# Fused attention and gated LoRA block: row sums in a new order, and the first layer norm's work divided anew

## The diff under test

- The order of the adds on VectorE: the diagonals come first and then the rest, in order of steps; the first is copied only where it stands alone, the second is added to it. Before, units with j over 0 began by adding step 1 to diagonal 0.
- VectorE does the first two adds of a unit and then normalises the unit behind it; before, it normalised a unit right behind the unit's own adds.
- The chains: steps 0, 4, 7 and diagonal 2, for 0, 4, 8 and diagonal 1. In the last unit step 7 is summed by TensorE. A merge is issued at its own step, and not behind diagonal 3.
- In `end_sums` each part waits for its own data; for j = 3 the part of `acc` goes ahead of the chain's.
- At the start: epsilon is added by ScalarE's bias; the low parts of wk and of half of wq move from VectorE to GpSimd; wq is loaded in two halves; some loads are reordered; the high part of wk is made ahead of the last tile's square root; the 20 warm-up matmuls become 12 ahead, 4 between the tiles' transposes and 6 behind them.

```diff
--- before.py
+++ after.py
@@ -48,7 +48,7 @@
 NEG = -3.0e38
 FULL = 1.0e30
 AHEAD = 2
-WARM_UP = 20
+WARM_UP, BETWEEN, BEHIND = 12, 4, 6
 PASSES = ((0, 0), (0, 1), (1, 0))
 
 
...
@@ -194,7 +195,12 @@
             return [0, d, d + 1, d + 2, d + 3] + list(range(1, d)) if j else list(range(TT))
 
         LAG = 3
-        SUMS = {0: "DDPD", 1: "CDDDDCDD", 2: "CDDDCDDDDCDD", 3: "CDDDCDDDCDDDDCDD"}
+        SUMS = {0: "DDPD", 1: "CDDDDDCD", 2: "CDDDCDDDDDCD", 3: "CDDDCDDCDDDDDDCD"}
+        LAST_SUMS = "CDDDCDDPDDDDDDCD"
+
+        def sums_of(u):
+            return SUMS[u % NB] if u < KV * NB - 1 else LAST_SUMS
+
         steps = [(h, j, i) for h in range(KV) for j in range(NB) for i in order(j)]
         NS = len(steps)
 
@@ -279,7 +285,7 @@
 
 
         def steps_with(u, letter):
-            return [k for k in range(NS) if unit(k) == u and SUMS[u % NB][steps[k][2]] == letter]
+            return [k for k in range(NS) if unit(k) == u and sums_of(u)[steps[k][2]] == letter]
 
         chains = {u: steps_with(u, "C") for u in range(KV * NB) if steps_with(u, "C")}
         on_pe = {u: steps_with(u, "P") for u in range(KV * NB)}
@@ -294,11 +300,10 @@
         add_order, adds, aa = [], {}, 0
         for u in range(KV * NB):
             own = [k for k in range(NS) if unit(k) == u and k not in chains.get(u, []) + on_pe[u]]
-            if u % NB:
-                own.sort(key=lambda k: (diag(k) != 0, steps[k][2] != 1, k))
+            own.sort(key=lambda k: (diag(k) < 0, k))
             add_order.append(own)
             for n, k in enumerate(own):
-                aa += n > 0 or u % NB == 0
+                aa += 1
                 adds[k] = aa + (n == 0)
         N_ADDS = aa
 
@@ -344,14 +349,17 @@
             for t in range(TT):
                 sp.dma_start(x_all[:, t, :], x_t[0, :, t, :]).then_inc(x0_loaded[t], 16)
             sp.dma_start(wk_raw, wk.rearrange("(c p) n -> p c n", p=P)).then_inc(S["wk_loaded"], 16)
-            sp.dma_start(wq_raw, wq.rearrange("(c p) n -> p c n", p=P)).then_inc(S["wq_loaded"], 16)
+            for half, done in enumerate(("wq_loaded", "wq_loaded1")):
+                sp.dma_start(wq_raw[:, half * C // 2:(half + 1) * C // 2, :],
+                             wq.rearrange("(c p) n -> p c n", p=P)[:, half * C // 2:(half + 1) * C // 2, :]
+                             ).then_inc(S[done], 16)
             sp.dma_start(wvag_raw, wvag.rearrange("(c p) n -> p c n", p=P)).then_inc(S["wvag_loaded"], 16)
+            sp.dma_start(lB_raw, loraB).then_inc(S["lB_loaded"], 16)
+            sp.dma_start(wT_raw, wT.rearrange("(c p) n -> p c n", p=P)).then_inc(S["wT_loaded"], 16)
+            sp.dma_start(x_all[:, TT:2 * TT, :], x_t[1]).then_inc(S["x1_loaded"], 16)
             for t in range(TT):
                 sp.dma_start(gateb_b[:, t, :], gate_b.broadcast_to((P, NE))).then_inc(S["gateb_loaded"], 16)
-            sp.dma_start(lB_raw, loraB).then_inc(S["lB_loaded"], 16)
-            sp.dma_start(wT_raw, wT.rearrange("(c p) n -> p c n", p=P)).then_inc(S["wT_loaded"], 16)
             sp.dma_start(bias_b[:, :], bias.broadcast_to((P, E))).then_inc(S["bias_loaded"], 16)
-            sp.dma_start(x_all[:, TT:2 * TT, :], x_t[1]).then_inc(S["x1_loaded"], 16)
             sp.dma_start(x_all[:, 2 * TT:3 * TT, :], x_t[2]).then_inc(S["x_loaded"], 16)
             sp.dma_start(wo_raw, wo.rearrange("(c p) n -> p c n", p=P)).then_inc(S["wo_loaded"], 16)
 
@@ -508,6 +516,12 @@
                 pool.tensor_tensor(parts[1][whole], raw, parts[0][whole].bitcast(F32), ALU.subtract
                                    ).then_inc(S[done], 1)
 
+            pool.wait_ge(S["wk_hi"], 1)
+            pool.tensor_tensor(wk_s[1][:, :, :], wk_raw, wk_s[0][:, :, :].bitcast(F32), ALU.subtract
+                               ).then_inc(S["wk_split"], 1)
+            pool.wait_ge(S["wq_hi"], 1)
+            pool.tensor_tensor(wq_s[1][:, 0:C // 2, :], wq_raw[:, 0:C // 2, :],
+                               wq_s[0][:, 0:C // 2, :].bitcast(F32), ALU.subtract).then_inc(S["wq_split0"], 1)
             split(wvag_raw, wvag_s, "wvag_loaded", 1, "wvag_split")
             split(lB_raw, lB_s, "lB_loaded", 2, "lB_split")
             pool.wait_ge(S["wT_hi"], 1)
@@ -574,11 +588,7 @@
                     pool.affine_select(out=p, in_=p, compare_op=ALU.is_ge, fill=0.0, base=0,
                                        pattern=[[0, G], [1, P]], channel_multiplier=-1
                                        ).then_inc(S["mask_done"], 1)
-                if diag(k) == TT - 1:
-                    for n in range(k - TT + 1, k):
-                        if n in merge_no:
-                            merge(n)
-                elif diag(k) < 0 and k in merge_no:
+                if k in merge_no:
                     merge(k)
 
 
@@ -593,16 +603,17 @@
         def _(act):
             a = nc.scalar.activation
             def deviation(n):
-                act.wait_ge(S["var_ready"], TT + n)
+                act.wait_ge(S["var_ready"], n)
                 a(std[:, :], meanvar[:, :, 1], ACT.Sqrt).then_inc(S["std_ready"], 1)
 
 
             for t in range(TT):
-                act.wait_ge(S["var_ready"], t + 1)
-                a(std[:, t:t + 1], meanvar[:, t, 1:2], ACT.Sqrt).then_inc(S["std_ready"], 1)
-
-            act.wait_ge(S["wk_loaded"], 16)
-            a(wk_s[0][:, :, :], wk_raw, ACT.Copy).then_inc(S["wk_hi"], 1)
+                if t == TT - 1:
+                    act.wait_ge(S["wk_loaded"], 16)
+                    a(wk_s[0][:, :, :], wk_raw, ACT.Copy).then_inc(S["wk_hi"], 1)
+                act.wait_ge(S["mean_made"], t + 1)
+                a(std[:, t:t + 1], meanvar[:, t, 1:2], ACT.Sqrt, bias=eps_b[:, :]).then_inc(S["std_ready"], 1)
+
             act.wait_ge(S["wq_loaded"], 16)
             a(wq_s[0][:, 0:C // 2, :], wq_raw[:, 0:C // 2, :], ACT.Copy).then_inc(S["wq_hi"], 1)
 
@@ -612,7 +623,7 @@
                     act.wait_ge(S["xT_done"], jb * C + c + 1)
                     a(xT[0][:, c, :], bank[4 + c], ACT.Copy).then_inc(S["xh_ready"], 1)
                 if first:
-
+                    act.wait_ge(S["wq_loaded1"], 16)
                     a(wq_s[0][:, C // 2:C, :], wq_raw[:, C // 2:C, :], ACT.Copy).then_inc(S["wq_hi"], 1)
                 act.wait_ge(S["k_done"], jb + 1)
                 if not first:
@@ -722,6 +733,9 @@
                 tiles = [(t, c) for t in range(TT) for c in range(C)]
                 for t, c in tiles if first else sorted(tiles, key=lambda tc: tc[1]):
                     if first and c == 0:
+                        if t:
+                            for _ in range(BETWEEN):
+                                mm_(bank[0][:, 0:P], ident[:, :], ident[:, :], start=True, stop=True)
                         pe.wait_ge(S["xn_ready"], t + 1)
                     last = nc.tensor.transpose(bank[4 + c][:, t * P:(t + 1) * P], xn[:, t, c * P:(c + 1) * P],
                                                ident[:, :])
...
@@ -795,6 +809,8 @@
             for _ in range(WARM_UP):
                 mm_(bank[0][:, 0:P], ident[:, :], ident[:, :], start=True, stop=True)
             transposes(0, True)
+            for _ in range(BEHIND):
+                mm_(bank[0][:, 0:P], ident[:, :], ident[:, :], start=True, stop=True)
             stage_a(0, True)
             with pe.Fori(1, NB - 1) as jb:
                 stage_a(jb, False)
@@ -891,19 +907,19 @@
 
                 u = unit(k)
                 ring_free("unit", u)
-                if u in chains:
-                    pe.wait_ge(S["merged"], 16 * merges_to[u])
-                begun = False
-                for n in chains.get(u, [])[:1] + on_pe[u]:
-                    p, c0 = held(n)
+                parts = [(held(n), first_q(n), None) for n in on_pe[u]]
+                own = ((acc[u % 2], 0), 0, (S["added"], adds[add_order[u][-1]]))
+                if u not in chains:
+                    parts.append(own)
+                else:
+                    chained = (held(chains[u][0]), 0, (S["merged"], 16 * merges_to[u]))
+                    parts += [own, chained] if u % NB == NB - 1 else [chained, own]
+                for n, ((p, c0), q0, ready) in enumerate(parts):
+                    if ready:
+                        pe.wait_ge(*ready)
                     for g in range(G):
-                        mm_(sum_bank(u)[g * D:(g + 1) * D, first_q(n):TB], ones32[:, :],
-                            p[:, g, c0:c0 + TB - first_q(n)], start=not begun, stop=False, skip_group_check=True)
-                    begun = True
-                pe.wait_ge(S["added"], adds[add_order[u][-1]])
-                for g in range(G):
-                    last = mm_(sum_bank(u)[g * D:(g + 1) * D, :], ones32[:, :], acc[u % 2][:, g, :],
-                               start=not begun, stop=True, skip_group_check=True)
+                        last = mm_(sum_bank(u)[g * D:(g + 1) * D, q0:TB], ones32[:, :], p[:, g, c0:c0 + TB - q0],
```

(31 more changed lines are left out.)

## What the kernel has to compute

```python
xn = (x - mean(x)) / sqrt(var(x) + 1e-5)
q, k, v = xn @ Wq, xn @ Wk, xn @ Wv
w = softmax(where(causal, q @ k.T / sqrt(32), -inf))        # per head, 2048 x 2048
s = (w @ v).reshape(2048, 512) @ Wo
logits = xn @ gate_w.T + gate_b                             # 8 experts, the top 2 are taken
f = xn @ W.T + b + sum_over_top2(gate * (xn @ A_e.T) @ B_e.T)
out = x + s * silu(f)
```

## Baseline

| | before |
|---|---|
| time, median of 3 runs | 520.17 us (518.07 to 521.07) |
| the profiled execution: its own time, its span | 521.31 us, 519.8 us |
| busy: TensorE, VectorE, ScalarE, GpSimd | 498.5, 347.1, 341.2, 128.3 us |
| chain that ended last: TensorE, VectorE, ScalarE, DMA | 68%, 14%, 7%, 6% |
| exponentials (L669) | 432, mean 791 ns |
| adds of two full tiles or parts (L1172, acc<-acc,prob) | 88, mean 1864 ns |
| first matmuls of the end sums (L900) | idle before 6.9 us, released by DMA prob<-prob |
| end sums of acc (L905) | idle before 2.2 us, 1.9 of it released by VectorE acc |
| merges: 12 of 1024 KB, 12 of 768 KB | 8.0 and 7.2 us from issue to landing (median) |

### One profiled run, no edit

The page is one execution under the profiler, slowest core; times in us unless marked ns, Lnnn a source line. Parts: engine busy times, 40 slices in busy tenths (PEclk is TensorE's granted clock), DMA queues, the critical chain, the costliest instruction groups (busy, mean ns, idle before and its releaser), DMA issues.

```text
span 519.8 us, 11046 instructions
## 1 busy us (share of the span) xinstructions
PE 498.5 (96%) x4462; PEld 282.7 (54%) x4462; DVE 347.1 (67%) x456; ACT 341.2 (66%) x582; POOL 128.3 (25%) x129
## 2 busy tenths in 40 slices
PE   7999999999999999999999998999999999969996
PEld 7787888888885433333433333343333333317885
DVE  6566375284244579697768796677896787965554
ACT  3532242332415989898988996898997898981320
POOL 1570000000202230314232213322133213054440
PEclk9899999999999999999999999999999999998999
DMA  7890230420594377369665567855675353763542
GB/s 233 314 338 8 95 109 1 136 65 1 181 213 140 54 153 162 62 132 195 120 130 122 102 131 161 147 108 112 122 151 122 61 98 59 130 165 122 182 164 100
DMA packets 32036, 67.60 MB, mean 130 GB/s; under 512 B 3825, under 2 KB 10993, under 8 KB 30449
## 3 DMA queue, kind: packets, MB, share of 16 engines
q1 hardware_dynamic: 23920, 44.87, 29.2%
q0 software_dynamic: 8064, 22.02, 24.5%
HBM read 29.92 MB, written 14.94 MB: 86 GB/s over the span
## 4 chain that ended last, share of the span: by engine, by line
PE 68%; DVE 14%; ACT 7%; DMA 6%; POOL 2%; issue 2%; SPq 0%; DVEq 0%; ACTq 0%
PE banks L808 15%; PE banks L885 15%; DVE acc L1172 11%; PE banks L740 11%; PE banks L757 10%; PE banks L937 9%; ACT prob L669 6%; DMA prob<-prob 5%; PE banks L905 3%; PE banks L710 2%; DMA g_all<-in_wq 2%; POOL y_s0l L588 1%; PE banks L900 1%; PE banks L726 1%; DVE meanvar L987 1%
## 5 line engine op out<-in xcount | busy, mean ns | idle before, releaser
L669 ACT ACTIVATE prob<-banks 128x512 f32<-128x512 f32 (+3 forms) x432 | 262.9, 791 | 33.5 <-PE banks L808 33.5
L1172 DVE TENSOR_TENSOR acc<-acc,prob 128x2048 f32<-128x2048 f32 (+2 forms) x88 | 164.0, 1864 | 11.4 <-POOL prob L574 1.2
L885 PE MATMUL banks<-prob,v_all 128*32 128x512 f32 (+3 forms) x1280 | 146.2, 539 | 0.2 <-POOL prob L574 0.2
L808 PEld LDWEIGHTS banks<-q_stack,k_stack 32*128 32x128 f32 x1920 | 80.8, 183 | 113.0 <-ACT prob L669 91.9
L808 PE MATMUL banks<-q_stack,k_stack 32*128 32x512 f32 (+3 forms) x1920 | 141.7, 390 | 0.5 <-ACT prob L669 0.4
L574 POOL TENSOR_SCALAR_AFFINE_SELECT prob<-prob 128x512 f32<-128x512 f32 x64 | 56.9, 908 | 148.3 <-ACT prob L669 148.3
L1172 DVE TENSOR_TENSOR acc<-prob 128x2048 f32<-128x2048 f32 (+1 forms) x16 | 34.5, 2158 | 31.4 <-ACT prob L669 31.4
L885 PEld LDWEIGHTS banks<-prob,v_all 128*32 128x32 f32 x1280 | 27.1, 108 | 50.1 <-ACT prob L669 36.2
L565 POOL DMA_DIRECT2D prob<-prob x24 | 25.9, 1078 | 83.8 <-ACT prob L669 54.6
L1179 DVE STREAM_TRANSPOSE sumT<-banks 128x512 f32<-128x512 f32 x16 | 11.5, 717 | 23.9 <-PE banks L905 23.9
L1204 DVE TENSOR_TENSOR o_st<-banks,g_all 128x512 f32<-128x512 f32 x16 | 11.1, 692 | 23.0 <-PE banks L937 23.0
(11 more groups left out here) (145 smaller groups left out, 609.6 us busy)
## 6 DMA issues: line engine op xcount, KB each, us to landing
prob<-prob POOLq DMA_DIRECT2D x12, 1024.0 KB, 8.0
prob<-prob POOLq DMA_DIRECT2D x12, 768.0 KB, 7.2
k_stack<-k_scr SPq DMA_DIRECT2D x64, 128.0 KB, 5.6
q_stack<-q_scr SPq DMA_DIRECT2D x32, 256.0 KB, 5.7
x_re<-in_x SPq DMA_DIRECT2D x4, 1024.0 KB, 6.4
out<-o_st SPq DMA_DIRECT2D x16, 256.0 KB, 2.0
x_all<-in_x SPq DMA_DIRECT2D x3, 1024.0 KB, 14.0
x_all<-in_x SPq DMA_DIRECT2D x4, 256.0 KB, 3.6
```

The lines of the kernel that those rows point to most:

```text
L669: a(prob[slot_of[m]][:, g0:g1, c:TB], banks[:, b:b + g1 - g0, c:TB], ACT.Exp, scale=SCALE).then_inc(S["exp_done"], 1)
L808: return mm_(to, k_stack[rows, k_slot, s, col:col + P], q_stack[rows, q_slot, m, q0:TB], start=start, stop=stop, skip_group_check=True)
L885: last = mm_(y_bank[g * D:(g + 1) * D, q0:TB], v_all[:, i, h * D:(h + 1) * D], p[:, g, c0:c0 + TB - q0], start=(i == 0), stop=last_of_unit(k))
L1172: v.tensor_tensor(to[:, :, q0:TB], before[:, :, q0:TB], p[:, :, c0:c0 + TB - q0], ALU.add).then_inc(S["added"], 1)
```

## A guess before measuring

TensorE was taken to lead the attention stage, with ScalarE and VectorE also close to full, so only stalls could be won. 520.2 - 7 (stalls) - 2.5 (start) = 510.7 us; predicted 511 us, range 505.5 to 516.5.

## Timing with the edit

Change in run time: +1.4%.

The changed kernel took 527.74 us (median of 4 runs, 526.66 to 528.87) where the kernel before took 520.62 us (median of 4, 518.07 to 521.49): a ratio of 1.0145 with an interval of 1.0103 to 1.0187. It became slower, by 1.4%, and the whole interval lies above 1.

A forecast was written before the change was run, and what follows sets the result against it.

The forecast's parts named there:

- the way to end slower, near 525 us: Attention stage: late normalising frees the sum bank too late, TensorE waits 0.9 us per unit, stalls stay; chance of slower 0.06.
- the idle time of VectorE: Attention stage: it would mostly absorb a 0.3 to 0.5 us copy and 0.5 us of wider add per unit.
- 510.7 us: Whole kernel: the forecast sum, 520.2 us less 7 us of stalls and 2.5 us at the start.
- the 7 us of gain: Attention stage: a good third of the estimated 17 us of stalls in four heads would be won.
- 71.7 us of work at TensorE's full rate: One attention head: 64.3 us of score and value rounds plus 7.4 us of row sums, as an estimate.
- 17 us in four heads: Attention stage: stalls of some 4.2 us a head, all that the change could win there.
- 1.8 us of adds leave the tail of each of twelve: Attention stage, VectorE: with diagonals first, about 1.8 us of late adds leave the end of each of twelve units.
- wait for step 1: VectorE in attention: 31.8 us waiting for exponentials, as its first add needs step 1, five steps into a unit.
- the 6.9 us that the end sums waited for merges: Before L900: last-merge stall; step 7 for step 8 starts it one round earlier, and the last unit loses a merge.
- The start: Before and into the projections: 2.5 us won together, which the continuous projections carry on.
- an earlier first projection: Start: split load, no epsilon add and split work moved to GpSimd give about 1.2 us; projecting began at 14.19 us.
- bridging the gap: Start: idle matmuls give about 1.3 us, against some eight first matmuls issuing 0.43 us apart, later ones 0.23 us.

## Afterwards

### Why the prediction was wrong

**The main cause.** VectorE normalised a unit only after two adds of the next one, and the second of these adds waits for GpSimd's mask of diagonal 1. The finished sums lay in their bank meanwhile, and TensorE, which takes its banks in a fixed ring, stood for that bank: 8.3 us in 12 waits, the longest 3.47 us in the second unit. With normalising put back behind the unit's own adds, and nothing else, the kernel took 518.37 us where the changed one took 527.74 us: 9.4 us, more than the whole loss. By the units' lengths 9.0 us were expected. Up to 1.75 us of the loss, as an estimate, are a granted clock of 0.72 and 0.93 from 175 to 185 us, just behind the longest of these stalls; with normalising put back it was 1.00 there.

**The step that failed.** The prediction named this mechanism as the way to end slower, near 525 us, and gave it 0.06. In its sum the wait for the sum bank stood at nothing, and the idle time of VectorE was to hide the late normalising. It put the price at 0.9 us a unit; the waits came to 0.7 us on the mean (8.3 us in 12), but one was 3.47 us, three 0.76 to 0.92 us and eight under 0.3 us. That its 525 us lay near the measured 527.74 us is in part luck: 525 is its 510.7 us and 16 times 0.9 us, which keeps the 7 us of gain that it said would stay away; without them it is 532 us. The chance could have been read from the timeline of the kernel before:

```profile
169.63 1.07 PE L905 MATMUL banks<-acc,ones 128*32 128x512 f32 x8
...
172.35 0.92 PE L808 MATMUL banks<-q_stack,k_stack 32*128 32x256 f32 x24
...
173.09 0.65 POOL L574 TENSOR_SCALAR_AFFINE_SELECT prob<-prob 128x512 f32<-128x512 f32 x1 [1.95 <-ACT prob L669]
```

Unit 0 has only three rounds, its sums were ready at 170.7 us, and the round of scores that needed their bank began at 172.35 us. The mask of diagonal 1 of the next unit ended at 173.74 us, to be followed by an add of 1.8 us. With two adds ahead of it the transpose could not start before 175.5 us, where before it stood at 170.77 us. The prediction set the two adds against VectorE's idle time and not against the moment when the bank was needed.

**The size of the stalls.** The prediction took a head of 75.88 us, subtracted 71.7 us of work at TensorE's full rate, and held 17 us in four heads to be stalls, of which 7 us would be won. The changed kernel lost 9.94 us in units 1 to 15. The room was smaller than the sum had it: the head taken held a wait of 1.65 us for a merge, and the next head took 74.63 us. TensorE's matmuls waited 1.9 us in all for VectorE's last adds before the change, in 4 units, while the prediction let 1.8 us of adds leave the tail of each of twelve. The best kernel tried, with normalising after one add and both masks ahead of the merge, took 513.73 us beside 519.12 us for the kernel before. Its units 1 to 15 took 286.20 us (from 168.55 to 454.75 us) for 290.28 us: 4.1 us won, not 7, and at a granted clock of 1.00 in all of these units in both kernels.

**The diagonals first.** It was forecast that VectorE would no longer wait for step 1. This came: its adds' wait for exponentials fell from 31.8 to 3.5 us. But waits for masks, 33.4 + 17.1 us, took its place, which the prediction did not count. With the diagonals first and the new start, but normalising, chains and merges as before, the kernel took 516.7 us (ratio 0.9893, 0.9824 to 0.9962), and its units 1 to 15 took 286.24 us, as few as in the best kernel (286.20 us). So the whole gain there was had without any late normalising and without the new chains. The adds became wider, in that kernel 202.0 us busy for 198.5 us (176.1 + 25.9 for 164.0 + 34.5), and it was faster all the same.

**The merges.** The prediction counted the 6.9 us that the end sums waited for merges as a stall to win. 4.34 us of them lay in the last unit, where TensorE then stood another 1.33 us, put down to GpSimd's split of y, before the output stage began. In the kernel before:

```profile
461.76 3.14 POOL L588 TENSOR_TENSOR y_s0l<-yT,y_s0h 128x512 fp32r<-128x512 f32 x1 [4.61 <-ACT y_s0h L692]
...
464.82 1.06 PE L900 MATMUL banks<-prob,ones 128*32 128x512 f32 x8 [4.34 <-DMA prob<-prob]
...
468.86 0.77 PE L937 MATMUL banks<-wo_h,y_s0h 128*128 128x512 f32 x1 [1.33 <-POOL y_s0l L588]
```

How much of the 4.34 us was on the path is open. The profile's chain goes through the split and not through the merge. But by the program the first output matmul needs only the first of the four splits, which ended at 464.90 us, and the whole output tile needs the fourth, which ended at 468.62 us. From the copy of y to the first output matmul it took 8.30 us before, and 6.10 us in the changed kernel, where no merge held back the last sums. The runs with and without the new chains, normalising put back, were 518.37 and 516.7 us, and show no gain by the new chains; in the profiles their units 1 to 15 took 289.07 us with the new chains and 286.24 us with the old. Issuing the merge between the masks of diagonals 2 and 3 did no harm in the changed kernel (527.18 us with both masks first, for 527.74 us), but with normalising after one add it was worth 23 us (536.88 for 513.73 us): there VectorE had no slack, and the third add of the unit looked at came 2.0 us later.

**The start.** The prediction put it at 2.5 us. It expected 1.2 us from an earlier first projection and 1.3 us from bridging the gap. In the changed kernel the first projection began 0.47 us later than before (14.66 for 14.19 us), since a tile of the layer norm took 2.61 us beside GpSimd's new subtraction; the matmuls at 0.63 us were gone, and the attention stage began 1.25 us earlier. Over all seven profiles with the new start, the first projection began at 13.10 to 13.68 us in five and at 14.66 and 15.07 us in two. The attention stage began at 158.49 to 159.04 us in four, and in three at 160.34 to 160.76 us, where it had been 160.29 us before; these three had a granted clock of 0.68 to 0.75 from 45 to 50 us and the other four 1.00. So the new start won 1.3 to 1.8 us in some executions and nothing in others. Alone in the kernel before, the start gave a ratio of 0.9984 (0.995 to 1.0018), 519.27 us for 520.74 us. In the changed kernel's profile unit 0 lost 1.36 us again at a granted clock of 0.86 and then 0.80 (of 2.4 GHz, a mean of the full and the half clock) from 160 to 170 us, where the kernel before had 1.00:

```profile
165.00:170.00 5.00, 5.00 (x67) 2.39 (x64) 2.16 (x2) 3.36 (x6) 2.49 (x2) 0.80 0.31 88
```

Just before, both kernels had TensorE waiting 0.35 us for ScalarE at the same place, and the profiles of two other kernels with the new start held 1.00 there. Why the clock fell in one and not in the other is open.

**Busy is not progress.** TensorE was busy for 96% of the span in both profiles, while units 1 to 15 took 9.94 us longer. The Trainium skill, "Trainium Kernel Development and Optimization", section Performance Expectations, says that matmul busy time is a poor measure of how close a kernel is to its limit, as matmuls are pipelined. This case agrees: only the row of waits and the units' lengths showed the loss.

### What to carry to other kernels

When work of another unit is slipped in between a result and the step that frees its buffer, compare two moments: when the slipped-in work can finish, with the waits that it brings along, and when the buffer is next asked for. Idle time of the engine that does it says nothing on this. In an engine's in-order queue, put the short operation that another engine waits for (a mask) ahead of the issue of a transfer that nobody needs yet; here it was worth nothing while there was slack and 23 us where there was none. And where two engines race for the same moment, one profile shows one way out only: look at the same place in every run that shares the code.

### What the runs showed of the hardware

GpSimd and VectorE held each other up on SBUF. A mask of 0.64 us took 2.11 us when it started 0.13 us behind a VectorE add of two SBUF tiles of 1.75 us; with the add ending at 272.31 us and the mask at 272.80 us, the mask seems to have waited for its end. The other way round, a VectorE operation of 0.55 us took 2.61 us beside a GpSimd subtraction that had started 0.02 us earlier. The Trainium skill, "SBUF — State Buffer", section "SBUF: two separate sides", calls the port pair that the two engines share an exclusive lock: whichever starts first keeps it for the whole instruction, and the other blocks. Both rows agree with that. In the kernel with the start alone, VectorE's operation on the same tile is recorded 0.05 us ahead of the subtraction (10.51 and 10.56 us) and still took 2.68 us, while a lead of 0.14 us in another kernel left it at 0.55 us; so recorded starts as close as 0.05 us do not tell which of the two will be held. The mean of the 64 masks was 909 ns in the changed kernel, 1346 ns with normalising after one add, and 1052 ns with the masks ahead of the merge as well.

The collision alone was not the loss of 23 us, as the fastest kernel had it too.
